# Three split matmuls against one unsplit 32-bit matmul in a mixture-of-experts and attention block

**Trace summary.** One profiled execution on the slowest core, in us unless ns is written; L12 is line 12 of the kernel. 1 busy time (PEld: TensorE's weight loads), 2 busy tenths in 40 slices (PEclk: granted clock), 3 DMA queues, 4 the chain that ended last, 5 costly groups with the idle time before them and its releaser, 6 DMA issues. The chain is left out here.

```text
span 1711.7 us, 35733 instructions
## 1 busy us (share of the span) xinstructions
PE 1625.4 (95%) x11328; PEld 1134.8 (66%) x11328; DVE 1024.7 (60%) x4571; ACT 736.2 (43%) x1317; POOL 355.4 (21%) x697
## 2 busy tenths in 40 slices
PE   7898999999899999999989999899999999898998
PEld 5765766767667666666656667576676766555567
DVE  5674756657376674755738567375765748372724
ACT  4333362544425344362533635336253453434343
POOL 1122040312203122040320403104031220403020
PEclk9998998999999998999989999899999999988889
DMA  3303031030300304012030210303003030303000
GB/s 108 81 2 81 2 71 19 20 69 3 82 8 20 68 3 82 8 49 41 21 70 2 58 31 21 70 2 73 16 20 69 3 81 2 75 8 75 8 2 13
DMA packets 66787, 65.74 MB, mean 38 GB/s; under 512 B 5016, under 2 KB 62112, under 8 KB 66208
## 3 DMA queue, kind: packets, MB, share of 16 engines
q1 hardware_dynamic: 66592, 63.34, 17.4%
HBM read 33.18 MB, written 29.36 MB: 37 GB/s over the span
## 5 line engine op out<-in xcount | busy, mean ns | idle before, releaser
L888 PE MATMUL down_ps<-w_sb,hid 128*128 128x128 f32 x4096 | 658.7, 296 | 4.6 <-ACT hid L518 4.5
L518 ACT ACTIVATE hid<-up_ps,b_sb 128x512 f32<-128x512 f32 x512 | 351.8, 687 | 656.6 <-PE up_ps L855 650.5
L888 PEld LDWEIGHTS down_ps<-w_sb,hid 128*128 128x128 f32 x4096 | 542.8, 197 | 106.8 <-issue 80.8
L496 POOL TENSOR_SCALAR_AFFINE_SELECT prob<-prob 128x256 f32<-128x256 f32 x512 | 216.1, 427 | 647.8 <-ACT prob L526 646.8
L797 DVE CUSTOM_DVE_ANT_0 score_junk<-score_ps,mask_sb 128x128 bf16<-128x128 f32 x736 | 231.2, 353 | 135.3 <-PE score_ps L958 132.3
L634 DVE SCALAR_TENSOR_TENSOR y_out<-down_ps,gates,y_out 128x128 f32<-128x128 f32 x512 | 155.4, 345 | 235.4 <-PE down_ps L888 233.3
L526 ACT ACTIVATE prob<-score_ps 128x384 f32<-128x384 f32 x512 | 247.0, 488 | 100.9 <-PE score_ps L982 90.2
L853 PE MATMUL up_ps<-xf_hi,w_hi 128*128 128x512 f32 x512 | 257.0, 502 | 22.8 <-issue 21.4
L855 PE MATMUL up_ps<-xf_hi,w_lo 128*128 128x512 f32 x512 | 207.4, 405 | 0.0
L854 PE MATMUL up_ps<-xf_lo,w_hi 128*128 128x512 f32 x512 | 207.3, 405 | 0.0
L634 DVE SCALAR_TENSOR_TENSOR x<-down_ps,gates,x 128x128 f32<-128x128 f32 x512 | 155.0, 345 | 63.9 <-PE down_ps L888 63.7
(11 more groups left out here) (101 smaller groups left out, 1341.3 us busy)
## 6 DMA issues: line engine op xcount, KB each, us to landing
q_st<-zq SPq DMA_DIRECT2D x32, 384.0 KB, 6.1
k_st<-zk SPq DMA_DIRECT2D x32, 384.0 KB, 10.0
zq<-q_part SPq DMA_DIRECT2D x16, 384.0 KB, 2.4
zk<-k_part SPq DMA_DIRECT2D x16, 384.0 KB, 2.6
x_in<-x_dram SPq DMA_DIRECT2D x16, 256.0 KB, 10.4
zq<-q_part SPq DMA_DIRECT2D x16, 256.0 KB, 2.7
zk<-k_part SPq DMA_DIRECT2D x16, 256.0 KB, 2.9
out_dram<-y_out SPq DMA_DIRECT2D x16, 256.0 KB, 2.3
```

Of the source, the lines that this page charges most:

```text
L496: nc.gpsimd.affine_select(out=diag, in_=diag, compare_op=ALU.is_ge, fill=0.0, base=0, pattern=[[0, 2], [1, P]], channel_multiplier=-1)\
L518: nc.scalar.activation(hid[:, t % 4, :], up_ps[:, t % 2, :], ACT.Relu, bias=b1_sb[:, t:t + 1]).then_inc(up_relued, 1)
L888: last = mm(down_ps[:, half, tt % 2, :], hid[:, (2 * e + j) % 4, tt * P:(tt + 1) * P], w2_sb[:, e, j, :], start=j == 0, stop=j == 1)
```

**Timings so far.**

| | before |
|---|---|
| time of three runs, us | 1702.5, 1709.1, 1715.8 |
| span of the profiled execution, us | 1711.7 |
| mean granted TensorE clock | 0.957 |
| TensorE (PE) matmuls, busy | 1625.4 us, 95% |
| TensorE weight loads (PEld), busy | 1134.8 us, 66% |
| VectorE (DVE) busy | 1024.7 us, 60% |
| ScalarE (ACT) busy | 736.2 us, 43% |
| GpSimd (POOL) busy | 355.4 us, 21% |
| PE waits for the transfer of k_st (L958) | 26.2 us |
| PE "issue" idle before L853 of the up tiles | 21.4 us |
| PE waits for xn of DVE (L669) | 13.4 us |
| PE waits for the split token tile and W1 | 1.9 us and 1.3 us |

**Reference program.**

```python
def _L0_ffn_ref(x, Wr, br, W1, b1, W2, b2):        # E = 8 experts, D = 128, H = 256
    logits = jnp.einsum('btd,de->bte', x, Wr) + br
    topv, topi = jax.lax.top_k(logits, 2)
    sel_mask = jax.nn.one_hot(topi, E, dtype=logits.dtype).sum(-2) > 0
    gates = jax.nn.softmax(jnp.where(sel_mask, logits, neg_inf), axis=-1)
    h = jax.nn.relu(jnp.einsum('btd,edh->bteh', x, W1) + b1)
    out = jnp.einsum('bte,bteh,ehd->btd', gates, h, W2)
    return out + jnp.einsum('bte,ed->btd', gates, b2)

def _L0_attn_ref(x, Wq, bq, Wk, bk, Wv, bv, Wo, bo):
    Q = split_heads(x @ Wq.T + bq)
    K = split_heads(x @ Wk.T + bk)
    V = split_heads(x @ Wv.T + bv)
    scores = jnp.einsum('bhid,bhjd->bhij', Q, K) / jnp.sqrt(jnp.float32(hd))
    scores = jnp.where(causal_mask, -jnp.inf, scores) + decay
    attn = jax.nn.softmax(scores, axis=-1)
    out = jnp.einsum('bhij,bhjd->bhid', attn, V)
    return out.transpose(0, 2, 1, 3).reshape(B, T, D) @ Wo.T + bo

x = x + 0.5 * _L0_ffn_ref(_layernorm(x), ...)
x = x + _L0_attn_ref(_layernorm(x), ...)
x = x + 0.5 * _L0_ffn_ref(_layernorm(x), ...)
```

**Patch.** The three matmuls on high and low parts become one matmul on the float32 operands, for the up tiles, the router, the query and the key. The tensors of the parts, the instructions that fill them and the semaphores between them are gone. The router's product writes only its 8 rows. The token tile of the feed-forward layers is now copied out of PSUM by ScalarE alone. The waits that protected the normalised tokens (xn) and the attention's transposed tokens (xt) go by the TensorE steps that read them.

```diff
@@ tensor
-            def three(out, hi, lo, x_hi, x_lo):
-                mm(out, hi, x_hi, start=True, stop=False)
-                mm(out, hi, x_lo, start=False, stop=False)
-                return mm(out, lo, x_hi, start=False, stop=True)
...
-                        if n == 0:
-                            pe.wait_ge(w1_split, t // 4 + 1)
...
-                        three(up_ps[:, t % 2, :], w1_hi[:, w], w1_lo[:, w], xf_hi[:, n % 2, :], xf_lo[:, n % 2, :])\
+                        mm(up_ps[:, t % 2, :], w1_f[:, w], xf[:, n % 2, :], start=True, stop=True)\
                             .then_inc(up_filled, 1)
...
-                        if n == 0:
-                            pe.wait_ge(router_split, 2)
-                        three(shared_ps[:, :], wr_hi[:, :], wr_lo[:, :], xf_hi[:, n % 2, :], xf_lo[:, n % 2, :])\
+                        mm(shared_ps[0:E, :], wr_f[:, :], xf[:, n % 2, :], start=True, stop=True)\
                             .then_inc(shared_filled, 1)
...
-                            pe.wait_ge(qk_split, 3)
...
-                        pe.wait_ge(xsplit, ph.count(lambda o: 2 * (c + o) + 2))
-                        three(shared_ps[:, :], wqk_hi[:, j, :], wqk_lo[:, j, :], xa_hi[:, :], xa_lo[:, :])\
+                        mm(shared_ps[:, :], wqk_f[:, j, :], xt[:, :], start=True, stop=True)\
                             .then_inc(shared_filled, 1)
@@ scalar
-                        nc.scalar.activation(w1_hi[:, w], w1_f[:, w], ACT.Copy).then_inc(w1_hi_done, 1)
...
-                            act.wait_ge(xsplit, ph.count(lambda o: 2 * (k + o)))
+                            act.wait_ge(shared_filled, shared_count(ph, ("project_v", k - 1)))
                         nc.scalar.activation(xt[:, :], shared_ps[:, :], ACT.Copy).then_inc(shared_emptied, 1)
...
-                        nc.scalar.activation(xf_hi[:, n % 2, :], shared_ps[:, :], ACT.Copy).then_inc(xf_hi_done, 1)
+                        nc.scalar.activation(xf[:, n % 2, :], shared_ps[:, :], ACT.Copy).then_inc(shared_emptied, 1)
@@ vector
-                        nc.vector.tensor_copy(wr_hi[:, 0:E], wr_f[:, :]).then_inc(router_split, 1)
-                        nc.vector.tensor_tensor(wr_lo[:, 0:E], wr_f[:, :], wr_hi[:, 0:E].bitcast(F32), ALU.subtract)\
...
-                        nc.vector.tensor_tensor(w1_lo[:, w], w1_f[:, w], w1_hi[:, w].bitcast(F32), ALU.subtract)\
...
-                        nc.vector.tensor_copy(wqk_hi[:, :, :], wqk_f[:, :, :]).then_inc(qk_split, 1)
-                        nc.vector.tensor_tensor(wqk_lo[:, :, :], wqk_f[:, :, :], wqk_hi[:, :, :].bitcast(F32),
...
-                            dve.wait_ge(xf_hi_done, ph.count(lambda o: call(which, k + o)))
+                            dve.wait_ge(shared_filled, shared_count(ph, xn_free(which, k)))
...
-                        nc.vector.tensor_copy(xa_hi[:, :], xt[:, :]).then_inc(xsplit, 1)
-                        nc.vector.tensor_tensor(xa_lo[:, :], xt[:, :], xa_hi[:, :].bitcast(F32), ALU.subtract)\
...
-                        nc.vector.tensor_tensor(xf_lo[:, n % 2, :], shared_ps[:, :], xf_hi[:, n % 2, :].bitcast(F32),
-                                                ALU.subtract).then_inc(shared_emptied, 1)
```

More of the change, by code:

```diff
@@ L5 @@
 F32 = mybir.dt.float32
-F32R = mybir.dt.float32r
 BF16 = mybir.dt.bfloat16
@@ L121, in steps @@
     if c == -2:
-        beside += [(("split_router",), 25, 0)] + [(("split_w1", n), 27 + n // 2, 0) for n in range(4)]
+        pass
     if c == -1:
-        beside += [(("split_qk",), 12, 0)]
+        beside += [(("scale_bias",), 12, 0)]
     for k in range(32):
@@ L179, in macaron_kernel @@
         w1_f = sb("w1_f", [P, E * HID])
-        w1_hi = sb("w1_hi", [P, E * HID], F32R)
-        w1_lo = sb("w1_lo", [P, E * HID], F32R)
         w2_sb = sb("w2_sb", [P, E, 2, D])
@@ L185, in macaron_kernel @@
         wr_f = sb("wr_f", [P, E])
-        wr_hi = sb("wr_hi", [P, P], F32R)
-        wr_lo = sb("wr_lo", [P, P], F32R)
         br_sb = sb("br_sb", [E, 1])
@@ L190, in macaron_kernel @@
         wqk_f = sb("wqk_f", [P, 2, D])
-        wqk_hi = sb("wqk_hi", [P, 2, D], F32R)
-        wqk_lo = sb("wqk_lo", [P, 2, D], F32R)
         wv_sb = sb("wv_sb", [P, D])
@@ L217, in macaron_kernel @@
         xt = sb("xt", [P, CH])
[L218 to L221, removed]
+        xf = sb("xf", [P, 2, CH])
         logit = sb("logit", [P, TT, E])
@@ L266, in macaron_kernel @@
         rest_loaded = sem("rest_loaded")
[L267 to L271, removed]
+        bias_scaled = sem("bias_scaled")
         cleared = sem("cleared")
@@ L283, in macaron_kernel @@
         xn_done = [sem(f"xn_done{i}") for i in range(2)]
-        xsplit = sem("xsplit")
-        xf_hi_done = sem("xf_hi_done")
         shared_filled = sem("shared_filled")
@@ L345, in call, with xn_free @@
             return call_ff1(k) if which == 1 else call_ff2(k)
+        def xn_free(which, k):
+            n = call(which, k)
+            other = [(w, m) for w in (1, 2) for m in range(NC) if call(w, m) == n - 1]
+            return ("transpose_x",) + other[0]
         def hold(eng):
@@ L566, in body @@
                             act.wait_ge(rest_loaded, 16 * REST_LOADS)
+                            act.wait_ge(bias_scaled, 1)
                         act.wait_ge(shared_filled, shared_count(ph, s))
@@ L593, in _ @@
         def _(dve):
-            nc.vector.memset(wr_hi[:, :].bitcast(F32), 0.0).then_inc(rows_cleared, 1)
-            nc.vector.memset(wr_lo[:, :].bitcast(F32), 0.0).then_inc(rows_cleared, 1)
             def body(ph):
                 for s in steps(ph.c):
-                    if s[0] == "split_router":
-                        dve.wait_ge(router_loaded, 16 * ROUTER_LOADS)
-                        dve.wait_ge(rows_cleared, 2)
-                        nc.vector.tensor_copy(wr_hi[:, 0:E], wr_f[:, :]).then_inc(router_split, 1)
-                        dve.wait_ge(router_split, 1)
-                        nc.vector.tensor_tensor(wr_lo[:, 0:E], wr_f[:, :], wr_hi[:, 0:E].bitcast(F32), ALU.subtract)\
[L605 to L609, removed]
-                        nc.vector.tensor_tensor(w1_lo[:, w], w1_f[:, w], w1_hi[:, w].bitcast(F32), ALU.subtract)\
-                            .then_inc(w1_split, 1)
-                    if s[0] == "split_qk":
-                        dve.wait_ge(rest_loaded, 16 * REST_LOADS)
-                        nc.vector.tensor_copy(wqk_hi[:, :, :], wqk_f[:, :, :]).then_inc(qk_split, 1)
-                        nc.vector.tensor_scalar(bqs_sb[:, :], bq_sb[:, :], QSCALE, None, ALU.mult).then_inc(qk_split, 1)
-                        dve.wait_ge(qk_split, 1)
-                        nc.vector.tensor_tensor(wqk_lo[:, :, :], wqk_f[:, :, :], wqk_hi[:, :, :].bitcast(F32),
-                                                ALU.subtract).then_inc(qk_split, 1)
+                    if s[0] == "scale_bias":
+                        dve.wait_ge(rest_loaded, 16 * REST_LOADS)
+                        nc.vector.tensor_scalar(bqs_sb[:, :], bq_sb[:, :], QSCALE, None, ALU.mult)\
+                            .then_inc(bias_scaled, 1)
                     if s[0] == "down":
@@ L671, in body @@
                                 .then_inc(xn_done[m], 1)
[L672 to L676, removed]
-                        nc.vector.tensor_copy(xa_hi[:, :], xt[:, :]).then_inc(xsplit, 1)
-                        dve.wait_ge(xsplit, ph.count(lambda o: 2 * (k + o) + 1))
-                        nc.vector.tensor_tensor(xa_lo[:, :], xt[:, :], xa_hi[:, :].bitcast(F32), ALU.subtract)\
[L680 to L684, removed]
-                        nc.vector.tensor_tensor(xf_lo[:, n % 2, :], shared_ps[:, :], xf_hi[:, n % 2, :].bitcast(F32),
-                                                ALU.subtract).then_inc(shared_emptied, 1)
                     if s[0] == "gate":
```

**Effect.** The kernel now needs 3.3% more time.

The kernel became slower: 1769.4 us (median of four runs, 1766.1 to 1774.2) against 1705.8 us for the kernel before (median of four runs), a ratio of 1.033 with a 95% interval of 1.028 to 1.038.

| | before | after |
|---|---|---|
| span of the profiled execution, us | 1711.7 | 1770.6 |
| PE busy, us | 1625.4 | 1704.4 |
| PE idle (span less busy), us | 86.3 | 66.2 |
| PE weight loads, busy us | 1134.8 | 1001.6 |
| DVE busy, us | 1024.7 | 982.0 |

The account below looks back on a forecast made before the run. The prediction took TensorE, busy for 95% of the span, to set the time: 1709 us plus 75 us for 576 dearer products, less 4 us at the start, gave 1780 us, range 1745 to 1815 us.

Parts of the forecast that it names:

- that term: TensorE, 576 products of 512 columns: 1.01 us after against 0.88 us before, 0.13 us more each, 75 us in all.
- the down step that the prediction had as a bound: Down step between two score steps: eight instructions, 512 columns, 1.09 us, taken as the upper bound for an unsplit product.
- a saving on weight loads: Down step's 1.09 us includes weight loads that an unsplit product's two long instructions would hide; product taken at 1.01 us.
- The estimate from the 256-column instructions: Line L995: 128 more columns cost an instruction 117 ns at full clock, so a 512-column product takes 0.93 us.
- the estimated parting of the 1.59 us of the last stretch: Last stretch before the change: down step 0.85 us (eight times 107 ns), leaving 0.74 us for the up step.
- Nothing takes that back: Claim that nothing offsets the 75 us, since the splits lie on VectorE and ScalarE beside TensorE; only 4 us at the start.
- The removed splits: Splits on VectorE (60% busy) and ScalarE (43%): TensorE waits for them only at the start, 4 us gained.
- The rival,: Weight loads set the down instructions' 0.11 us spacing; a product takes 0.55 us, kernel about 1520 us; faster by over 1%: 0.05.

**Why the prediction was right, and which of its terms were not.**

The forecast was 1780 us with a range of 1745 to 1815 us, and 1769.4 us was measured, so the rise was forecast at 71 us and came out at about 60 us.

**The main cause of the slowdown** is the price of a 512-column product on TensorE, which was busy for 95% of the span: as one unsplit 32-bit matmul it holds the engine 0.16 to 0.18 us longer than as three float32r matmuls (a triple). Done twice in a row, nothing between them, the second triple took 0.70 us and the second unsplit product 0.86 us at the full clock; between two score steps the up tile took 0.88 us before and 1.06 us after. With the up tiles alone made unsplit, and every split left in place, the kernel already took 1759 us against 1714 us for the kernel before on the same chip.

**That an unsplit product is two instructions, each of which streams the columns twice,** fits the times. The mean of a 256-column instruction of the probabilities product exceeded that of a 128-column one by 122 ns (117 ns at the full clock), twice the 58 ns that 128 columns take in a float32r pass (0.23 us for 512); the two 512-column instructions of a product after start 0.43 us apart. With a fourth float32r pass added to all triples, a kernel of four passes with separate instructions took 1795 us, close above the unsplit 1769 us. The Trainium skill, on the page "FP8 and Floating Point Precision", section "TensorE Precision Notes", puts true FP32 at four passes through the array (high and low halves of both operands); the trace agrees as far as times can show it, with 0.86 us for the product, nearer to four float32r passes (0.92 us) than to three (0.70 us). The triples leave out one of the four, the low part by the low part. By this account that pass is what the change puts back, for 0.16 us where a float32r pass of its own costs 0.23 us; why it is cheaper was not tested.

**The size of that term was too small.** The prediction took 0.13 us a product and 75 us in all, from 1.01 us after against 0.88 us before. The 0.88 us was right; the product takes 1.06 us, near the 1.09 us of the down step that the prediction had as a bound. Back to back it takes only 0.86 us, so some 0.2 us come from its score neighbours on either side, as they do in the down step; a saving on weight loads, which the prediction counted on, hardly showed there. The estimate from the 256-column instructions, 0.93 us, was above the 0.86 us measured back to back, and the estimated parting of the 1.59 us of the last stretch into 0.85 us for the down and 0.74 us for the up step was off as well: they take 0.89 and 0.70 us. From the traces the term is 576 x 0.17 us = 98 us.

**"Nothing takes that back" was the step that failed.** It looked for a give-back only in the removed splits, 4 us at the start. TensorE's idle time fell by 20 us and the shortfall of its clock by 26 us. Each phase of the kernel became longer, while the transfers that bring its queries and keys back from DRAM did not (about 10 us from issue to landing in both). TensorE's wait for them fell from 26.2 to 17.6 us, and its late starts where the loop goes round from 21.4 to 15.1 us. Behind eight of the eleven such waits before, and behind all four late starts, the granted clock is at about half (1.2 GHz instead of 2.4) for some us of full work: it was 0.52 over the 7 us at and after one wait of 0.84 us. Behind another wait of 0.84 us it stayed at 1.00, and what decides between the two was not found. The Trainium skill, "TensorE: Matmul & The Clock Gate", section "What's actually happening", calls the throttled state the default, which activity releases. By that rule, fewer waits mean a faster clock, and the trace agrees: the mean granted clock rose from 0.957 to 0.973, and 19 of the 26 us of shortfall went at and behind these waits and late starts. The sum with both corrections is 98 - 20 - 26 = 52 us, or 55 us with the 3 us that the last two share put back; the spans differ by 59 us.

That longer products are what shortened the waits shows in six kernels with the same transfers: the two waits together fell from 47.6 us to 32.7 us with the change, to 18.0 us with every triple of the up tiles done twice, and to 12.8 us with every unsplit product of the up tiles done twice.

With the reload of queries and keys left out of both kernels (all but the first two chunks'), they stood 75 us apart instead of some 60: taking the stalls away laid more of the price open, though less than the 85 to 105 us expected, since other waits and stretches at the low clock remained. So the two errors, a price 23 us too small and a give-back missed by 42 us, largely cancelled. It was luck that the forecast came closer than its steps.

**The removed splits** were worth little, as expected. In the first 40 us TensorE was busy for 27.9 us before and 29.3 us after, so the start gained 1.5 us rather than 4. VectorE lost 43 us of busy time and TensorE 133 us of weight-load time without the kernel becoming faster. And with every split kept and the up tiles alone made unsplit, the kernel was already 2.8% slower, of the 3.3% of the whole change.

**The rival,** that a product would take 0.55 us because the spacing of the down step's instructions came from their weight loads, is refuted: the two long instructions of one product start 0.43 us apart, and the product takes 0.86 us.

**What to carry to other kernels.**

Count passes over the columns, not matmul instructions: here a 32-bit product of 512 columns on unsplit operands took 0.86 us against 0.70 us for three float32r products on halves, so on a TensorE-bound kernel the split pays as long as idle engines can do it. Where a stall is followed by a stretch at the low clock, it costs more than its idle time, and a longer or shorter phase changes the stall: after working out the cost of each step, ask what the new length does to the waits for transfers, in both directions. To price an instruction that sits among others, do it twice in a row and read the distance of the starts.

**What the runs showed of the hardware that was not expected.**

- The granted clock fell behind short waits, but not behind all of them: behind one wait of 0.84 us it was 0.52 over 7 us, behind another of 0.84 us it was 1.00. Taking off 34 us of boundary waits made the kernel before 51 us faster.
- At the turn of the loop TensorE's first product started 3.9 to 6.2 us late in the kernel before (3.6 to 4.0 us after) while the transfers of queries and keys ran, and at most 1.3 us late without those transfers. Which resource they share was not tested; the loading of instructions, which the profile shows as transfers of its own (2.4 MB in all), is one candidate.
- The first float32r matmul behind a step of another kind was followed by the second after 0.31 us, where all later ones stood 0.23 us apart, also when the next triple loaded the first weights again. A triple in a row of triples thus took 0.70 us. It is no price of the switch: the step in front of the triple reads shorter by the same 0.08 us.
